# A graph network kernel on one core: edge loads ahead of the weights, node products with both parts of x first, counts and edge sums ahead of the nodes

## The chip, the cores and the metric

One core of one Trainium2 chip. The metric is the device time of one execution in microseconds (us). The program runs alone; the granted TensorE clock was 1.00 over the whole profiled execution.

## The reference

128 nodes with 768 features, 2048 edges with 256 features. Two graph layers follow each other; the change touches only the start of the first. Cut to that:

```python
h = jnp.maximum(_layernorm(x, axis=-1), 0.0)
nodes = h @ Wn.T + bn
edge_proj = edge_attr @ We.T + be
for l in range(3):
    msgs = nodes[src] + nodes[dst] + edge_proj
    agg = segment_sum(msgs, dst, num_segments=n)
    h = jnp.concatenate([nodes, agg], -1) @ W1[l].T + b1[l]
    h = relu(layernorm(h, ln_g[l], ln_b[l]))
    nodes = h @ W2[l].T + b2[l] + nodes
# then attention over the nodes (Wqkv, Wo), x + ..., and a graph attention layer
```

Since `dst` has only 128 values, the sums over edges are products with matrices of zeros and ones: the edge features summed by target are `ef_sumT`, and the number of edges from node to node is the 128x128 matrix `countT`.

## The kernel before

Everything is written by hand: each engine has one list of instructions, run in order, with semaphores between the lists.

**Precision.** A float32 weight block is used as two parts in a format that TensorE takes in one pass: ScalarE copies it rounded into `w_hi` (`high`, L799), VectorE subtracts that from the block into `w_lo` (`low`, L1042). Activations are split in the same way (`hT_hi`, `hT_lo`). A product is three sets of passes: high by high (L380), high x by low weights (L383), low x by high weights (L389). A job is three 128-row chunks of weights against one half of the outputs; a weight group of 1152 KB holds two jobs. `hi_ready`, `lo_ready` and `job_used` count jobs. There are four job buffers, and eight slots in the ring for groups.

**The start, by engine.** SyncE issues all large loads in one queue: indices, edge features in four loads (`EF_LOADS`, four tiles of 128 edges each), `x` after the first, weight group 0 ahead of the last edge load, and group 1. Then it waits for `bias_split`, issues nine transfers that spread the split biases into rows (`brow`, L318), then `We` (L321), then the other groups as slots come free. ScalarE's queue loads the biases and the small constants (L744, L745; `cols`, `attn`, `W`).

VectorE fills `pick` and `brow`, turns the indices to floats, makes the sixteen target rows `oh_dst` (L981), splits the biases into three parts (L987 to L990), takes the statistics of `x` and normalises it (L993 to L1006), makes the sixteen source rows `oh_srcb` (L1016), copies the counts and then makes low parts.

ScalarE takes the square root for the norm (L749), copies the target rows to bfloat16 (`oh_dstb`, L806), takes the relu of the transposed `xhat` three times over (`turned_relus`, L757 to L768), and then makes high parts.

TensorE runs 46 matmuls of ones until data is there, the edge sums of eight tiles (`edge_features`, L429, four instructions a tile), the six transposes of `xhat` (`xhat_turn`, L412), the sums of four more tiles, the counts (L541), those of the last four tiles, and then `nodes_product(0, 0)`. This takes four jobs, half and part of x by turns. Between them stand `turn_counts` (the transposed counts and `v = W^T a`, L490 to L493), `nodes_shift` (the bias rows, L370), `edges_product` (`We` against the edge sums, L504 and L505) and `nodes_turn` (the transposes of the new nodes). VectorE takes `degree`, `mask` and four small vectors out of what `turn_counts` left (L1059 to L1066, the last counted by `vlr_ready`), and `edges_product` waits for these since it writes the same banks.

GpSimd makes constants, and fills a buffer when the edge sums are done.

The functions as they stand:

Of the kernel before, what the change touches and what calls it, by code (L numbers as in the profile page):

```python
# [33 lines left out]
FW = 2 * DH1 + 2  # L34
EF_PAD = 48
EF_ROWS = [(b - a) * DE + EF_PAD for a, b in zip(EF_LOADS, EF_LOADS[1:])]
EPS = 1e-5
# [27 lines left out]
def build(nc, x, idx, ef, wstream, we, wo, biases, small_in, out):  # L65
    ctx = ExitStack()
    with ctx:
# [3 lines left out]
        def sem(name):  # L71
            return ctx.enter_context(nc.semaphore(name))
# [135 lines left out]
        onehot_f, onehot_b = sem("onehot_f"), sem("onehot_b")  # L208
        bias_split = sem("bias_split")
        brow_zero, pick_ready = sem("brow_zero"), sem("pick_ready")  # L210
# [85 lines left out]
        def _(sp):  # L296
# [6 lines left out]
            for i in range(4):  # L303
                es = slice(EF_LOADS[i], EF_LOADS[i + 1])
                sp.dma_start(ef_sb[:, es, :], edge_rows(i)).then_inc(in_ef[i], 16)
                if i == 0:
                    sp.dma_start(x_sb[:], x).then_inc(in_x, 16)
                if i == 2:
                    load(0)
            for g in range(1, G_N):  # L310
                load(g)
            sp.wait_ge(bias_split, 1)
            sp.wait_ge(brow_zero, 1)
            r = 0
            for i, rows in enumerate(((L + 1) * C, (L + 1) * C, L * C)):
# [4 lines left out]
                r += rows  # L320
            sp.dma_start(we_sb[:], we).then_inc(in_we, 16)  # L321
            for g in range(G_N, GROUPS):
# [12 lines left out]
        def _(pool):  # L335
# [12 lines left out]
            pool.wait_ge(consts, 3)  # L348
            nc.gpsimd.tensor_copy(identb[:], ident[:]).then_inc(identb_ready, 1)

            pool.wait_ge(ef_psum, 1)
# [7 lines left out]
        def _(pe):  # L359
# [96 lines left out]
            def nodes_product(ver, j0):  # L456

                def passes_hi(half, part):
                    products_hi(banks[2 + half], j0 + 2 * part + half,
                                [hT_hi[:, part * HC + i, :] for i in range(HC)],  # L460
                                hT_hi_ready, C * ver + part * HC, start=ver == 0 and part == 0)

# [4 lines left out]

                if ver == 0:
                    passes_hi(0, 0)
                    passes_hi(1, 0)  # L470
                    turn_counts()
                    nodes_shift(0)
                else:
                    first_chunks(ver, j0)
                passes_lo(0, 0)
                passes_lo(1, 0)
                passes_hi(0, 1)
                passes_lo(0, 1)
                if ver == 0:
                    edges_product()  # L480
                passes_hi(1, 1)
                nodes_turn(ver, 0)
                passes_lo(1, 1)

            def turn_counts():
# [47 lines left out]

            edge_features(range(0, ET // 2))
            pe.wait_ge(consts, 3)
            xhat_turn(0)
            edge_features(range(ET // 2, ET - 4))

# [3 lines left out]
            mm.then_inc(count_psum, 1)  # L542
            edge_features(range(ET - 4, ET)).then_inc(ef_psum, 1)
            nodes_product(0, 0)

# [197 lines left out]
        def _(act):  # L743
            act.dma_start(bias_sb[:], biases).then_inc(in_bias, 16)  # L744
            act.dma_start(small[:], small_in).then_inc(in_small, 16)  # L745

            def std_of(n):
                act.wait_ge(stats_ready, n + 1)
                nc.scalar.activation(std[:], mv[:, 1:2], ACT.Sqrt, bias=eps[:]).then_inc(std_ready, 1)  # L749
# [53 lines left out]
            nc.scalar.activation(spare[:], eps[:], ACT.Sqrt)  # L803
            act.wait_ge(onehot_f, 4)
            std_of(0)
            nc.scalar.copy(oh_dstb[:], oh_dst[:]).then_inc(onehot_b, 1)  # L806
            turned_relus(0)
# [153 lines left out]
        def _(dve):  # L961
# [8 lines left out]
            V = nc.vector  # L970

            V.memset(pick[:], 0.0).then_inc(pick_ready, 1)
            V.memset(brow[:], 0.0).then_inc(brow_zero, 1)
            dve.wait_ge(pick_ready, 1)
            for i in range(3):
                V.memset(pick[32 * i:32 * i + 3, i, :], 1.0).then_inc(pick_ready, 1)
            dve.wait_ge(in_idx, 16)
# [7 lines left out]

            dve.wait_ge(in_bias, 16)
            link(V.tensor_copy(bias_p[:, 0, :], bias_sb[:]))  # L987
            link(V.tensor_tensor(bias_r[:, 0, :], bias_sb[:], bias_p[:, 0, :], ALU.subtract))
            link(V.tensor_copy(bias_p[:, 1, :], bias_r[:, 0, :]))
            V.tensor_tensor(bias_p[:, 2, :], bias_r[:, 0, :], bias_p[:, 1, :], ALU.subtract).then_inc(bias_split, 1)  # L990

# [22 lines left out]
            normalise(0, [x_sb[:, 0:HF], x_sb[:, HF:D]])  # L1014
            for j in range(ET):
                ins = V.tensor_scalar(oh_srcb[:, j, :], iota[:], idxf[:, 0, j:j + 1], None, ALU.is_equal)  # L1016
            ins.then_inc(onehot_b, 1)

# [25 lines left out]
            def hT_low(n, part):  # L1044
# [4 lines left out]
                                ALU.subtract).then_inc(hT_lo_ready, 1)  # L1049

            dve.wait_ge(count_psum, 1)
            V.tensor_copy(countT[:], banks[6][:, 0:128]).then_inc(count_ready, 1)
            low(0)
            low(1)
            hT_low(0, 0)
            low(2)
            hT_low(0, 1)
            dve.wait_ge(vlr_psum, 1)
# [269 lines left out]
```

## Time and profile before

| | |
|---|---|
| time, median of 3 runs | 155.18 us (154.93 to 155.33) |
| the profiled execution | 154.97 us, span 153.2 us |
| busy: TensorE matmuls, weight loads | 145.2 us, 131.2 us |
| busy: VectorE, ScalarE, GpSimd | 130.0, 112.1, 3.8 us |
| granted TensorE clock | 1.00 throughout |
| moved | 37.13 MB, mean 242 GB/s |

The span is from the first to the last instruction of the profiled execution; some 1.8 us lie around it. TensorE has two rows in the profile, its matmuls (PE) and the loads of the stationary operand (PEld), which run beside the matmul ahead. The ends of matmuls are modelled and overlap the next ones, so starts are the safer reading. In a row of the timeline stand the start, the time to the end of the merged instructions, the engine and line, and in brackets the idle time ahead of it with what ended it.

### The profile page before, as it was taken

What the parts mean: (1) busy time and instruction counts of PE and PEld (TensorE: products, weight loads), DVE (VectorE), ACT (ScalarE), POOL (GpSimd) and SP (SyncE); (2) the same over time, 40 slices, a digit from 0 to 9 for tenths busy, and PEclk for the clock granted to TensorE, in tenths of its full rate; (3) what the DMA queues carried; (4) which work ended last, traced back from release to release, by engine and by line L of the source; (5) the groups of instructions that cost most, each with busy time, mean ns of one, the idle gap of its engine ahead of it and who ended that gap; (6) DMA issues with size and microseconds to landing.
All of it is one profiled execution on the core that took longest, in us unless ns stands there. A gap on an engine that the chain in (4) does not pass through costs nothing.

```text
span 153.2 us, 2637 instructions
## 1 busy us (share of the span) xinstructions
PE 145.2 (95%) x968; PEld 131.2 (86%) x971; DVE 130.0 (85%) x226; ACT 112.1 (73%) x210; POOL 3.8 (2%) x16
## 2 busy tenths in 40 slices
PE   6999999999999999999999999999999999989980
PEld 6988999898879898869989887999999999969870
DVE  6986797999889799988979988969795997877584
ACT  3059624997598799779699759689679597638972
POOL 6000300000000000000000000000000000000000
PEclk9999999999999999999999999999999999999999
DMA  4999899999999999994896893096000000000002
GB/s 125 402 421 383 248 431 428 425 414 424 424 423 421 416 424 421 421 416 139 306 322 231 322 416 156 0 327 291 4 0 2 0 0 4 0 0 0 0 4 103
DMA packets 5858, 37.13 MB, mean 242 GB/s; under 512 B 1044, under 2 KB 1622, under 8 KB 2390
## 3 DMA queue, kind: packets, MB, share of 16 engines
q1 hardware_dynamic: 5625, 36.77, 60.7%
q10 hardware_dynamic: 221, 0.20, 0.4%
q8 instruction: 8, 0.13, 0.4%
q14 instruction: 4, 0.03, 0.1%
HBM read 36.52 MB, written 0.39 MB: 241 GB/s over the span
## 4 chain that ended last, share of the span: by engine, by line
PE 76%; DVE 13%; ACT 7%; issue 2%; ACTq 0%; DVEq 0%
PE bank L389 19%; PE bank L380 17%; PE bank L383 17%; PE bank L524 3%; DVE xhat L1006 3%; PE bank L412 2%; ACT shared L929 2%; DVE shared L981 2%; ACT shared L920 2%; DVE stats L993 2%; PE bank L613 2%; PE bank L418 2%; DVE shared L1016 2%; PE bank L370 2%; ACT ring L939 2%
## 5 line engine op out<-in xcount | busy, mean ns | idle before, releaser
L1042 DVE TENSOR_TENSOR w_lo<-ring,w_hi 128x1152 fp32r<-128x1152 f32 (+2 forms) x52 | 69.0, 1351 | 5.3 <-ACT w_hi L799 5.2
L799 ACT CAST w_hi<-ring 128x1152 fp32r<-128x1152 f32 (+2 forms) x52 | 58.8, 1159 | 8.9 <-PE bank L389 5.3
L389 PE MATMUL bank<-w_hi,aggT_lo 128*128 128x384 f32 (+2 forms) x90 | 20.7, 345 | 0.0
L380 PE MATMUL bank<-w_hi,nodesT_hi 128*128 128x384 f32 (+2 forms) x78 | 19.5, 357 | 0.1
L383 PE MATMUL bank<-w_lo,nodesT_hi 128*128 128x384 f32 (+2 forms) x78 | 17.8, 336 | 0.0
L389 PE MATMUL bank<-w_hi,nodesT_lo 128*128 128x384 f32 (+2 forms) x78 | 17.8, 336 | 0.0
L380 PE MATMUL bank<-w_hi,aggT_hi 128*128 128x384 f32 (+2 forms) x72 | 17.0, 344 | 0.0
L383 PE MATMUL bank<-w_lo,aggT_hi 128*128 128x384 f32 (+2 forms) x72 | 16.6, 338 | 0.0
L389 PEld LDWEIGHTS bank<-w_hi,aggT_lo 128*128 128x128 f32 x90 | 15.0, 189 | 1.1
L383 PEld LDWEIGHTS bank<-w_lo,nodesT_hi 128*128 128x128 f32 x78 | 13.3, 188 | 1.0
L389 PEld LDWEIGHTS bank<-w_hi,nodesT_lo 128*128 128x128 f32 x78 | 13.4, 188 | 0.7
L380 PEld LDWEIGHTS bank<-w_hi,nodesT_hi 128*128 128x128 f32 x78 | 12.9, 190 | 1.3 <-ACT nodesT_hi L860 0.4
L383 PEld LDWEIGHTS bank<-w_lo,aggT_hi 128*128 128x128 f32 x72 | 12.2, 189 | 1.1 <-DVE w_lo L1042 0.5
L380 PEld LDWEIGHTS bank<-w_hi,aggT_hi 128*128 128x128 f32 x72 | 12.1, 189 | 1.1
L749 ACT ACTIVATE std<-mv,eps 128x1 f32<-128x1 f32 x5 | 1.5, 294 | 11.5 <-DVE mv L996 11.5
L400 PEld LDWEIGHTS bank<-ones 128*128 128x128 bf16 x82 | 7.1, 127 | 2.5 <-POOL ones L338 1.3
L400 PE MATMUL bank<-ones 128*128 128x128 bf16 x82 | 7.8, 272 | 1.3 <-POOL ones L338 1.3
L777 ACT CAST nodesT_hi<-bank 128x384 fp32r<-128x384 f32 x8 | 3.8, 480 | 5.5 <-PE bank L418 5.5
L429 PE MATMUL bank<-shared 128*128 128x128 f32 x64 | 7.8, 278 | 0.0
L429 PEld LDWEIGHTS bank<-shared 128*128 128x128 f32 x64 | 7.5, 194 | 0.0
L412 PE MATMUL bank<-ident,xhat 128*128 128x128 f32 x30 | 5.9, 290 | 1.2 <-DVE xhat L1006 0.8
L759 ACT ACTIVATE hT<-bank,small 128x128 f32<-128x128 f32 x18 | 6.6, 473 | 0.0
(145 smaller groups left out, 225.5 us busy)
## 6 DMA issues: line engine op xcount, KB each, us to landing
ring<-wstream SPq DMA_DIRECT2D x26, 1152.0 KB, 10.2
ring<-wo SPq DMA_DIRECT2D x1, 2304.0 KB, 8.6
shared<-ef SPq DMA_DIRECT2D x4, 512.0 KB, 6.0
we_sb<-we SPq DMA_DIRECT2D x1, 768.0 KB, 4.6
x_sb<-x SPq DMA_DIRECT2D x1, 384.0 KB, 4.8
out<-ring SPq DMA_DIRECT2D x3, 128.0 KB, 1.7
small<-small_in ACTq DMA_DIRECT2D x1, 161.0 KB, 3.9
brow<-bias_p SPq DMA_DIRECT2D x6, 6.0 KB
```

What stands on the lines that cost most here:

```text
L380: pe.matmul(out, his[i], high_part(j)[:, i, :], start=start and i == 0, stop=False)
L383: pe.matmul(out, his[i], low_part(j)[:, i, :], start=False, stop=False)
L389: mm = pe.matmul(bank[:, 0:width(j)], los[i], high_part(j)[:, i, :], start=False, stop=stop and i == JU - 1)
L400: pe.matmul(banks[bank][:, 0:128], ones[:], ones[:], start=True, stop=True)
L412: mm = pe.transpose(turned(n, c)[1], xhat[:, c * 128:(c + 1) * 128], ident[:])
L429: mm = pe.matmul(banks[k][:, 0:128], ef_sb[:, j, k * 128:(k + 1) * 128], oh_dst[:, j, :], start=j == 0, stop=j == ET - 1)
L524: mm = pe.matmul(banks[6 + half][:, c % HC * 128:(c % HC + 1) * 128], nodes[:, c * 128:(c + 1) * 128], mixT[:], start=True, stop=True)
L759: nc.scalar.activation(out[:, c, :], src, ACT.Relu, scale=cols[:, l, c:c + 1], bias=cols[:, L + l, c:c + 1]).then_inc(done, 1)
L777: nc.scalar.copy(nodesT_hi[:, half * HC:(half + 1) * HC, :], bank3(4 + half, HC)).then_inc(nodesT_hi_ready, 1)
L799: nc.scalar.copy(high_part(j), loaded(j)).then_inc(hi_ready, 1)
L1006: ins = V.tensor_scalar(xhat[:, at:end], src[:, at - first:end - first], mv[:, 0:1], rstd[:, 0:1], ALU.subtract, ALU.mult)
L1042: V.tensor_tensor(low_part(j), loaded(j), high_part(j).bitcast(F32), ALU.subtract).then_inc(lo_ready, 1)
```

## The change

All edge loads go ahead of the weights, and `We` goes ahead of the bias transfers. The small constants are issued by GpSimd once edge load 1 is down, no longer by ScalarE. The bias split moves from VectorE to GpSimd, with semaphores between its steps. VectorE makes four source rows ahead of the statistics and twelve behind, and fills `pick` behind them. ScalarE copies the target rows ahead of the square root. TensorE takes ten edge tiles, the transposes, six edge tiles and then the counts. For version 0, `first_nodes` takes the place of `nodes_product`: each high weight job meets the high and the low part of x, and the low weights follow later; the bias rows move behind the first high job of part 1. VectorE's order of low parts follows that.

```diff
@@ sync
                 sp.dma_start(ef_sb[:, es, :], edge_rows(i)).then_inc(in_ef[i], 16)
                 if i == 0:
                     sp.dma_start(x_sb[:], x).then_inc(in_x, 16)
-                if i == 2:
-                    load(0)
-            for g in range(1, G_N):
+            for g in range(G_N):
                 load(g)
+            sp.dma_start(we_sb[:], we).then_inc(in_we, 16)
             sp.wait_ge(bias_split, 1)
             sp.wait_ge(brow_zero, 1)
...
-            sp.dma_start(we_sb[:], we).then_inc(in_we, 16)
@@ gpsimd
+            pool.wait_ge(in_bias, 16)
+            pool.wait_ge(onehot_f, 4)
+            nc.gpsimd.tensor_copy(bias_p[:, 0, :], bias_sb[:]).then_inc(bias_step, 1)
+            pool.wait_ge(bias_step, 1)
+            nc.gpsimd.tensor_tensor(bias_r[:, 0, :], bias_sb[:], bias_p[:, 0, :], ALU.subtract).then_inc(bias_step, 1)
+            pool.wait_ge(bias_step, 2)
+            nc.gpsimd.tensor_copy(bias_p[:, 1, :], bias_r[:, 0, :]).then_inc(bias_step, 1)
+            pool.wait_ge(bias_step, 3)
+            nc.gpsimd.tensor_tensor(bias_p[:, 2, :], bias_r[:, 0, :], bias_p[:, 1, :], ALU.subtract).then_inc(bias_split, 1)
+
+            pool.wait_ge(in_ef[1], 16)
+            pool.dma_start(small[:], small_in).then_inc(in_small, 16)
@@ tensor
+            def first_nodes():
+                def weigh_x(half, part, his, weights, last=False):
+                    for i in range(HC):
+                        mm = pe.matmul(banks[2 + half][:, 0:HF], his[:, part * HC + i, :], weights[:, i, :],
+                                       start=False, stop=last and part == 1 and i == HC - 1)
+                    return mm
+                def high_weights(half, part):
+                    j = 2 * part + half
+                    pe.wait_ge(hi_ready, j + 1)
+                    pe.wait_ge(hT_hi_ready, (part + 1) * HC)
+                    for i in range(HC):
+                        pe.matmul(banks[2 + half][:, 0:HF], hT_hi[:, part * HC + i, :], high_part(j)[:, i, :],
+                                  start=part == 0 and i == 0, stop=False)
+                    pe.wait_ge(hT_lo_ready, part + 1)
+                    weigh_x(half, part, hT_lo, high_part(j))
+                def low_weights(half, part):
+                    j = 2 * part + half
+                    pe.wait_ge(lo_ready, j + 1)
+                    weigh_x(half, part, hT_hi, low_part(j), True).then_inc(job_used, 1)
+                high_weights(0, 0)
+                high_weights(1, 0)
+                turn_counts()
+                low_weights(0, 0)
+                low_weights(1, 0)
+                high_weights(0, 1)
+                nodes_shift(0)
+                low_weights(0, 1)
+                edges_product()
+                high_weights(1, 1)
+                nodes_turn(0, 0)
+                low_weights(1, 1)
...
-            edge_features(range(0, ET // 2))
+            edge_features(range(0, TURN_AT))
             pe.wait_ge(consts, 3)
             xhat_turn(0)
-            edge_features(range(ET // 2, ET - 4))
+            edge_features(range(TURN_AT, ET)).then_inc(ef_psum, 1)
...
-            edge_features(range(ET - 4, ET)).then_inc(ef_psum, 1)
-            nodes_product(0, 0)
+            first_nodes()
@@ scalar
-            act.dma_start(small[:], small_in).then_inc(in_small, 16)
...
+            nc.scalar.copy(oh_dstb[:], oh_dst[:]).then_inc(onehot_b, 1)
             std_of(0)
-            nc.scalar.copy(oh_dstb[:], oh_dst[:]).then_inc(onehot_b, 1)
@@ vector
+            V.memset(brow[:], 0.0).then_inc(brow_zero, 1)
             V.memset(pick[:], 0.0).then_inc(pick_ready, 1)
-            V.memset(brow[:], 0.0).then_inc(brow_zero, 1)
-            dve.wait_ge(pick_ready, 1)
-            for i in range(3):
-                V.memset(pick[32 * i:32 * i + 3, i, :], 1.0).then_inc(pick_ready, 1)
...
-            link(V.tensor_copy(bias_p[:, 0, :], bias_sb[:]))
-            link(V.tensor_tensor(bias_r[:, 0, :], bias_sb[:], bias_p[:, 0, :], ALU.subtract))
-            link(V.tensor_copy(bias_p[:, 1, :], bias_r[:, 0, :]))
-            V.tensor_tensor(bias_p[:, 2, :], bias_r[:, 0, :], bias_p[:, 1, :], ALU.subtract).then_inc(bias_split, 1)
+            source_rows(range(0, SRC_FIRST))
...
+            source_rows(range(SRC_FIRST, ET)).then_inc(onehot_b, 1)
+            dve.wait_ge(pick_ready, 1)
+            for i in range(3):
+                V.memset(pick[32 * i:32 * i + 3, i, :], 1.0).then_inc(pick_ready, 1)
...
+            hT_low(0, 0)
+            hT_low(0, 1)
+            low(0)
             dve.wait_ge(count_psum, 1)
             V.tensor_copy(countT[:], banks[6][:, 0:128]).then_inc(count_ready, 1)
-            low(0)
             low(1)
-            hT_low(0, 0)
             low(2)
-            hT_low(0, 1)
```

with `SRC_FIRST = 4` and `TURN_AT = 10`. The branches for version 0 fall out of `nodes_product`.

## Rows read from the trace of the kernel before

**Rows 1.** The page's chain that ended last, shares by engine.
```profile
PE 76%; DVE 13%; ACT 7%; issue 2%; ACTq 0%; DVEq 0%
```

**Rows 2.** Timeline, TensorE's weight loads: start us, us, engine, line, operation.
```profile
6.04 3.78 PEld L429 LDWEIGHTS bank<-shared 128*128 128x128 f32 x32
...
10.32 0.64 PEld L412 LDWEIGHTS bank<-ident,xhat 128*128 128x128 f32 x6 [0.50 <-issue]
...
10.93 1.86 PEld L429 LDWEIGHTS bank<-shared 128*128 128x128 f32 x16
...
13.25 0.90 PEld L541 LDWEIGHTS bank<-shared 128*128 128x128 bf16 x16 [0.46 <-DVE shared L1016]
...
14.11 1.86 PEld L429 LDWEIGHTS bank<-shared 128*128 128x128 f32 x16
...
15.89 0.48 PEld L380 LDWEIGHTS bank<-w_hi,aggT_hi 128*128 128x128 f32 x3
...
17.94 0.14 PEld L490 LDWEIGHTS bank<-ident,countT 128*128 128x128 f32 x1
...
18.86 0.21 PEld L370 LDWEIGHTS bank<-brow,pick 128*128 128x128 bf16 x2
...
19.13 1.05 PEld L389 LDWEIGHTS bank<-w_hi,aggT_lo 128*128 128x128 f32 x6
...
21.75 0.36 PEld L504 LDWEIGHTS bank<-ef_sumT,we_sb 128*128 128x128 f32 x2
...
26.72 0.53 PEld L380 LDWEIGHTS bank<-w_hi,nodesT_hi 128*128 128x128 f32 x3
```

**Rows 3.** Timeline, VectorE, 3 to 22 us.
```profile
3.54 3.22 DVE L981 TENSOR_SCALAR shared<-iota,idxf 128x128 f32<-128x128 bf16 x16
...
7.71 1.15 DVE L993 BATCH_NORM_STATS2 stats<-x_sb 128x6 f32<-128x384 f32 x2
...
9.73 0.87 DVE L1006 TENSOR_SCALAR xhat<-x_sb,mv,rstd 128x384 f32<-128x384 f32 x2
...
10.51 2.69 DVE L1016 TENSOR_SCALAR shared<-iota,idxf 128x128 bf16<-128x128 bf16 x16
...
18.52 1.36 DVE L1042 TENSOR_TENSOR w_lo<-ring,w_hi 128x1152 fp32r<-128x1152 f32 x1 [0.87 <-ACT w_hi L799]
...
20.26 0.28 DVE L1059 COPY degree<-bank 128x128 f32<-128x128 f32 x1
...
21.00 0.17 DVE L1066 COPY w_ft<-bank 64x6 f32<-64x6 f32 x1
```

**Rows 4.** Timeline, ScalarE, 9 to 24 us.
```profile
9.40 1.88 ACT L806 CAST shared<-shared 128x2048 bf16<-128x2048 f32 x1
...
13.29 2.20 ACT L799 CAST w_hi<-ring 128x1152 fp32r<-128x1152 f32 x2
...
22.36 1.47 ACT L799 CAST w_hi<-ring 128x1536 fp32r<-128x1536 f32 x1 [2.82 <-DMA ring<-wstream]
```

**Rows 5.** Timeline, SyncE's issues: weight groups 0 and 1, bias rows.
```profile
3.06 0.44 SPq L300 DMA_DIRECT2D ring<-wstream  x1
...
4.05 0.45 SPq L300 DMA_DIRECT2D ring<-wstream  x1
...
7.82 7.08 SPq L318 DMA_DIRECT2D brow<-bias_p  x9
```

**Rows 6.** DMA issues around 3.2, 4.2 and 15.1 us: KB, us to landing.
```profile
ring<-wstream SPq DMA_DIRECT2D x1, 1152.0 KB, 8.8
...
ring<-wstream SPq DMA_DIRECT2D x1, 1152.0 KB, 13.3
...
we_sb<-we SPq DMA_DIRECT2D x1, 768.0 KB, 4.6
```

**Rows 7.** Stretch 8 to 12 us: length, busy times, clock, DMA share, GB/s.
```profile
8.00:12.00 4.00, 3.66 (x34) 3.48 (x33) 3.47 (x16) 2.80 (x8) 0.00 (x0) 1.00 1.01 424
```

**Rows 8.** Timeline, GpSimd's cast of the identity.
```profile
2.80 0.29 POOL L349 CAST identb<-ident 128x128 bf16<-128x128 f32 x1
```

More of the change, by code:

```diff
@@ L35 @@
 EF_PAD = 48
+SRC_FIRST = 4
+TURN_AT = 10
 EF_ROWS = [(b - a) * DE + EF_PAD for a, b in zip(EF_LOADS, EF_LOADS[1:])]
@@ L208, in build @@
         onehot_f, onehot_b = sem("onehot_f"), sem("onehot_b")
-        bias_split = sem("bias_split")
+        bias_split, bias_step = sem("bias_split"), sem("bias_step")
         brow_zero, pick_ready = sem("brow_zero"), sem("pick_ready")
@@ L460, in passes_hi @@
                                 [hT_hi[:, part * HC + i, :] for i in range(HC)],
-                                hT_hi_ready, C * ver + part * HC, start=ver == 0 and part == 0)
+                                hT_hi_ready, C * ver + part * HC)
                 def passes_lo(half, part):
@@ L466, in passes_lo @@
                                 stop=part == 1)
[L468 to L474, printed above, removed]
+                first_chunks(ver, j0)
                 passes_lo(0, 0)
@@ L478, in nodes_product @@
                 passes_lo(0, 1)
-                if ver == 0:
-                    edges_product()
                 passes_hi(1, 1)
@@ L983, in _, with source_rows @@
                     ins.then_inc(onehot_f, 1)
-            dve.wait_ge(in_bias, 16)
-            link(V.tensor_copy(bias_p[:, 0, :], bias_sb[:]))
-            link(V.tensor_tensor(bias_r[:, 0, :], bias_sb[:], bias_p[:, 0, :], ALU.subtract))
-            link(V.tensor_copy(bias_p[:, 1, :], bias_r[:, 0, :]))
-            V.tensor_tensor(bias_p[:, 2, :], bias_r[:, 0, :], bias_p[:, 1, :], ALU.subtract).then_inc(bias_split, 1)
+            def source_rows(js):
+                for j in js:
+                    ins = V.tensor_scalar(oh_srcb[:, j, :], iota[:], idxf[:, 0, j:j + 1], None, ALU.is_equal)
+                return ins
+            source_rows(range(0, SRC_FIRST))
             def stats_half(half, src):
@@ L1014, in _ @@
             normalise(0, [x_sb[:, 0:HF], x_sb[:, HF:D]])
-            for j in range(ET):
-                ins = V.tensor_scalar(oh_srcb[:, j, :], iota[:], idxf[:, 0, j:j + 1], None, ALU.is_equal)
-            ins.then_inc(onehot_b, 1)
+            source_rows(range(SRC_FIRST, ET)).then_inc(onehot_b, 1)
+            dve.wait_ge(pick_ready, 1)
+            for i in range(3):
+                V.memset(pick[32 * i:32 * i + 3, i, :], 1.0).then_inc(pick_ready, 1)
             def nodesT_low(ver, half):
```

## The prediction

> **What bounds the kernel now.** I read the page's chain first, because it says which engine's work sets the end: TensorE holds three quarters of it and a transfer none [rows 1]. So a change gains only where TensorE stands still, or where something else lets it start earlier. I then went through the timeline of TensorE's weight loads up to the first layer, since each matmul of this kernel has its own load and the loads start when the matmuls can [rows 2]. The reader is to see one stream from 6.04 us on with two holes. The first is 0.50 us before the transposes of xhat at 10.32: the row names no releaser (issue), but their operand is the normalised x of VectorE, made from 9.73 to 10.60 in two pieces [rows 3]. The second is 0.46 us before the counts at 13.25: they wait for VectorE's sixteen source rows, which end at 10.51 + 2.69 = 13.20 [rows 3]. After 13.25 the loads follow each other into the node products at 15.89 and beyond. The whole that could be had here is 0.96 us.
>
> Everything later hangs on this stream: matmul counts do not change, the nodes are read back when the node products end, and the first layer's casts and subtractions on ScalarE and VectorE wait for buffers that TensorE frees. What is saved before the node products is kept if nothing on the way becomes the new wait. So the sum is a walk along the new order.
>
> **VectorE's part.** Its four bias instructions go to GpSimd (they stand between the end of the target rows, 3.54 + 3.22 = 6.76, and the statistics at 7.71 [rows 3]), four source rows come ahead of the statistics, and three small fills of pick go behind. I leave the start of the target rows at 3.54; the fills are gone from ahead of it, but the indices may not be there sooner, so up to half a microsecond more may come free. Target rows end at 6.76, the four source rows cost 4 x 2.69/16 = 0.67, the statistics start at 7.43 instead of 7.71, and the last piece of x is ready at 10.60 - 0.28 = 10.32. ScalarE now copies the target rows (1.88 us [rows 4]) before its square root, not behind it: from 6.80 to 8.68. The statistics end at 7.43 + 1.15 = 8.58 and have yet to be merged, so the copy hides behind them; what it is later than that, x is later too. The twelve other source rows end near 10.32 + 2.02 = 12.3.
>
> **TensorE's part.** Sixteen instructions of the edge sums take 1.86 us, 0.116 each [rows 2]. Ten tiles are 40 of them: 6.04 + 4.64 = 10.68, past the 10.32 at which x is ready: the first hole closes. The transposes take 0.61 (10.32 to 10.93). The other six tiles, 24 x 0.116 = 2.78, end at 14.07, where the counts start; their source rows were ready at 12.3: the second hole closes. The counts take 0.86 (13.25 to 14.11), so the node products could start at 14.93 instead of 15.89. The last four edge tiles are wanted at 10.68 + 0.61 + 8 x 0.116 = 12.2. They now stand ahead of the first weight group in the queue, so they land no later than that group did, 3.06 + 8.8 = 11.86 [rows 5, 6].
>
> **Is ScalarE there in time.** The transposes start 0.36 us later than before (10.68 against 10.32), and so does everything that ScalarE makes of them: the first weight cast starts at 13.29 + 0.36 = 13.65 and the two casts, 1.10 each, end at 14.75 and 15.85 [rows 4]. The first weight group has 512 KB more ahead of it, 1.24 us at the 424 GB/s of that stretch: 11.86 + 1.24 = 13.1, in time for the 13.65 [rows 7]. TensorE wants the first cast at 14.93 and the second after six passes of 0.171 us (twelve take 15.89 to 17.94), at 15.96. Both are there, by 0.18 and 0.11 us. Where they are not, that is the new start.
>
> **The new order of the node products.** The high weights now meet both parts of x (twelve passes, to 16.98), then come the transposed counts (0.92, from 17.94 to 18.86), and only then the low weights. VectorE now makes the low part of x first, then the first low weights: 14.75 + 1.36 = 16.1, then the counts, 0.3, ready by 16.4 for the 16.98. Low weights 2 end at 17.8, wanted at 18.4. The passes are the same in number, so the order costs nothing in itself. Walking on: 17.90 after the counts, 18.93 after six low passes, 19.96 after the six high passes of the second part. There the bias rows are wanted, 1.1 us later than the 18.86 of before. Then 0.27 for them (18.86 to 19.13) and 0.51 for three passes: the edge product could start at 20.74, against 21.75.
>
> **The queues.** On SyncE's queue We (768 KB) now goes ahead of the nine bias transfers, and these ahead of weight group 2. SyncE issues the nine in 7.08 us once the bias split is done (now from 7.82) and the next load after that. On GpSimd the split begins at 6.76, behind the target rows. No row has these four instructions on GpSimd. From below they cost what VectorE took, 0.95 in all; from above I take 0.6 each, twice its cast of 0.29 [rows 8], so 2.4. I take 1.5, nearer to the cast: split at 8.3, last issue done at 15.4, against 14.90 before. Before, the bias rows were down by 18.86, within 3.96 us of the last issue, and We by 14.9 + 4.6 = 19.5. Whatever their order, the same bytes are through the queue by 19.5, which leaves 0.4 us to 19.96. We is then not wanted before 20.74. Group 2 is issued within half a microsecond of before and loses the short pause of the queue ahead of it; its cast came at 22.36 [rows 4] and TensorE reads it in the first layer, from 26.72 [rows 2], so up to a microsecond of lateness there costs nothing. The small constants (161 KB) leave ScalarE's queue and are issued by GpSimd once the second edge load is down; they are wanted at 16.98, and I put their cost at nothing: issued near 8.5, they may take twice the time of the other early loads.
>
> GpSimd reads and writes SBUF beside VectorE here, and the rows before show no such overlap. The Trainium skill (SBUF — State Buffer, Who interferes with whom) says that the two share one pair of ports, held for a whole instruction. VectorE takes the pair in its faster modes or with two inputs from SBUF. By that rule each of GpSimd's four steps can wait out a VectorE instruction, and the sum would become that of the fourth rival below; no run here shows it yet.
>
> **The sum.** Two holes closed, -0.96. From below (least gain) the hand-over from ScalarE at 14.93 and 15.96 has only 0.1 to 0.2 us of slack, and a wake-up after a filled TensorE queue is not the one after a hole: I take off 0.15. So -0.8 us: the profiled execution goes from 154.97 to about 154.2, the span from 153.2 to 152.4. The median of the runs is 0.21 above the profiled execution, so 155.18 - 0.8 = 154.4. A change within 0.3% (0.47 us) can't be told from none here.
>
> **The rivals.**
> 1. *ScalarE becomes the start of the node products.* If the first weight group is held up as the second was, the casts are late: the second, with 1152 KB or 2.78 us behind the edge tiles' landing, would be due near 15.9 and landed at 4.05 + 13.3 = 17.35 [rows 5, 6]. A 1.4 us delay of the first: lands at 14.5, cast to 15.6, gain 0.3: 154.9. Half of such a delay: 154.7. Against it: the first group had no such delay. Chance 0.20, a third of it still over 0.3% faster.
> 2. *The gain is given back at the edge product.* This needs the vectors that VectorE makes after low weights 3, which need group 1. With its landing at 17.35: cast to 18.45, subtraction 1.36 [rows 3] and 0.04 to wake up to 19.85, then from the copy of degree to the last small copy 0.91 as before (20.26 to 21.00 + 0.17 [rows 3]), 20.76. TensorE is there at 20.74: a tie. Each tenth that group 1 lands later is lost: at 17.9 the gain is 0.4 and the time 154.8. Against it: the bias transfers no longer stand right behind this group. Chance 0.13, a quarter of it over 0.3% faster.
> 3. *The change does nothing.* Waits move from VectorE to the queues and the first layer starts as before: 155.2. For it: VectorE is as full in the first layer as TensorE is; against it: its work there waits for TensorE. Chance 0.07.
> 4. *The bias split on GpSimd is late and the change ends slower.* Bias rows land 7.08 + 3.96 = 11.04 us behind the split. The node products wait from a split at 8.9 on, and the whole gain is gone at 19.96 + 0.8 - 11.04 = 9.7; from 10.2 on the kernel is over 0.3% slower. If each of four steps of 0.29 waits out one instruction such as a statistics half (1.15/2 = 0.58), the split is at 6.76 + 3.48 = 10.24, the rows land at 21.3, and the time is 155.18 - 0.8 + 1.3 = 155.7. For it: VectorE is busy all this time. Against it: it would have to meet all four. Chance 0.10.
>
> **How the numbers follow.** The forecast has 0.50, with its own range of 154.1 to 154.6 (gain 1.1 with an earlier start of VectorE's rows, to 0.6). With rival 1 at 0.07 and rival 2 at 0.03 on the faster side, faster is 0.60; rival 1's other 0.13, rival 2's 0.10, rival 3's 0.07 and the mild end of rival 4, 0.01, make 0.31 for the same; slower is 0.09. The range reaches over rivals 1 to 3 and leaves out rival 4 and the thin end below: 153.9 to 155.4.
>
> **What would show it.** No idle ahead of the transposes and of the counts; transposes starting at 10.6 to 10.8; the first pass of the node products at 14.9 to 15.1, the edge product at 20.7 to 21.0, the first layer 0.8 us earlier than 26.7. GpSimd's last bias instruction ends by 8.9; the pass with the bias rows starts without a wait near 20. The prediction is wrong if the first pass waits for ScalarE's cast, if the passes with bias rows wait for a transfer, if the edge product waits for VectorE's copies, or if the first layer's subtractions come late enough that TensorE waits for low weights it did not wait for before.

## The result

| | before | changed |
|---|---|---|
| median of 20 runs | 154.99 us (154.93 to 156.05) | 155.88 us (155.16 to 156.59) |
| profiled execution, its span | 154.97 us, 153.2 us | 155.16 us, 153.0 us |

The ratio is 1.0051, 95% interval 1.0037 to 1.0065: slower by half a per cent, where 0.5% faster was forecast. The profiled execution of the changed kernel is the fastest of its twenty, so its profile understates the loss. It already shows where the time goes. These are TensorE's weight loads after the change, against [rows 2]:

```profile
6.04 4.63 PEld L442 LDWEIGHTS bank<-shared 128*128 128x128 f32 x40
...
10.59 0.69 PEld L425 LDWEIGHTS bank<-ident,xhat 128*128 128x128 f32 x6
...
11.25 2.76 PEld L442 LDWEIGHTS bank<-shared 128*128 128x128 f32 x24
...
13.93 0.99 PEld L585 LDWEIGHTS bank<-shared 128*128 128x128 bf16 x16
...
14.88 0.48 PEld L505 LDWEIGHTS bank<-w_hi,aggT_hi 128*128 128x128 f32 x3
...
16.91 0.14 PEld L534 LDWEIGHTS bank<-ident,countT 128*128 128x128 f32 x1
...
20.88 0.13 PEld L383 LDWEIGHTS bank<-brow,pick 128*128 128x128 bf16 x2 [1.02 <-issue]
21.07 0.52 PEld L495 LDWEIGHTS bank<-w_lo,aggT_hi 128*128 128x128 f32 x3
...
21.58 0.36 PEld L548 LDWEIGHTS bank<-ef_sumT,we_sb 128*128 128x128 f32 x2
...
26.56 0.53 PEld L393 LDWEIGHTS bank<-w_hi,nodesT_hi 128*128 128x128 f32 x3
```

Both holes are gone. The node products start at 14.88 (forecast 14.93) instead of 15.89, the counts are turned at 16.91 (16.98). A microsecond has been gained. Then one hole of 1.02 us stands ahead of the pass with the bias rows: 20.88 instead of 19.86. The edge product starts at 21.58, 0.17 ahead of before, and so does the first layer, 26.56 against 26.72. In this execution the gain was made and, but for 0.17 us, given back on one wait. The matmul row of the same pass names what it waited for, and the chain that ended last, which held no transfer before [rows 1], now runs through it; first the timeline, then two rows of the chain (start, us, what):

```profile
20.91 0.48 PE L383 MATMUL bank<-brow,pick 128*128 128x384 bf16 x2 [0.73 <-DMA brow<-bias_p]
```

```profile
13.72 0.72 SPq L319
14.48 6.29 DMA brow<-bias_p
```

The issue of the last of the nine bias transfers began at 14.48 and the transfer was down 6.29 us later, at 20.77. Before, all nine were down by 18.86 [rows 2, 5]. GpSimd's split and ScalarE's first casts were done when the forecast had them done, or earlier. GpSimd's rows and ScalarE's casts of the first three weight groups, the latter against [rows 4]:

```profile
6.36 0.37 POOL L353 CAST bias_p<-bias_sb 66x128 bf16<-66x128 f32 x1 [3.25 <-DVE shared L1020]
...
6.82 0.42 POOL L355 TENSOR_TENSOR bias_r<-bias_sb,bias_p 66x128 f32<-66x128 f32 x1
...
7.68 0.42 POOL L359 TENSOR_TENSOR bias_p<-bias_r,bias_p 66x128 bf16<-66x128 f32 x1
...
8.04 0.68 POOL L362 DMA_DIRECT2D small<-small_in  x1
8.13 7.07 SPq L319 DMA_DIRECT2D brow<-bias_p  x9
...
13.38 2.21 ACT L841 CAST w_hi<-ring 128x1152 fp32r<-128x1152 f32 x2
...
16.87 2.22 ACT L841 CAST w_hi<-ring 128x1152 fp32r<-128x1152 f32 x2 [0.96 <-DMA ring<-wstream]
...
22.78 1.47 ACT L841 CAST w_hi<-ring 128x1536 fp32r<-128x1536 f32 x1 [3.70 <-DMA ring<-wstream]
```

The split is done at 8.10 (forecast 8.3) and the nine issues at 15.20 (15.4). So it is not the issue that is late but the landing. The page's DMA rows for 12 to 24 us, 0.3 us a slot (busy share in tenths, GB/s), show where the time is. Before:

```profile
DMA  9999999988321491399699999899999798999989
GB/s 427 502 399 430 430 399 430 454 340 206 60 23 15 79 256 42 132 328 369 287 410 379 430 543 369 369 399 461 461 492 492 338 399 369 430 457 461 461 369 430
```

and changed:

```profile
DMA  9999899899999999993592899578899969999999
GB/s 387 445 383 492 369 430 447 369 399 369 410 399 461 399 410 324 377 187 33 68 160 82 328 389 481 154 246 369 369 461 399 492 277 492 430 399 492 461 399 399
```

In both, the rate falls from over 400 GB/s to some 15 to 190: at 15.0 to 17.1 us before, with one slot of 256, and at 17.1 to 18.6 changed. I had read this as a pause for want of work that the new order would fill. But the changed kernel had begun to issue group 2 at 15.24, and the hole is still there, later and 0.6 us shorter. It comes with the bias rows: nine transfers of 24 or 18 pieces of 256 bytes. In `rows_pool`, a kernel below whose rows GpSimd issues, the same row has no slot under 297 GB/s:

```profile
GB/s 399 348 408 403 444 405 399 442 343 381 383 391 331 396 297 384 410 444 381 432 345 463 391 430 399 430 430 461 369 461 430 399 430 399 461 369 461 430 430 399
```

(SyncE issues group 2 at 5.15 us there, so the rows' queue and the time of the next issue changed together.) What the sixteen DMA engines do in the hole is not shown. They are busy for only 3, 5 and 2 tenths of three of its slots, and the 198 pieces of 256 bytes took 4.7 us of engine time together, 0.3 us for each of sixteen.

The packets of the changed kernel's trace also show how the rows can be late when their bytes are not. All 198 pieces had begun by 18.16 us, yet the last of the nine transfers counts as down at 20.77. A transfer is down when sixteen signals have come, 48 for three as TensorE waits for them. Of We's 128 pieces, ahead of the rows in the queue, 124 had begun by 17.32; the last four began one after the other, at 18.40, 18.78, 19.02 and 19.25. That fits one engine that is behind and whose signals for the rows come behind its part of We; the trace does not name the engine of a packet, so this is not shown. Put behind We, the rows come behind its 1.85 us (768 KB at the 424 GB/s of [rows 7]) and behind its latest pieces.

### The profile page after: what moved, and what is told of

It is laid out like the page before. It is cut to its first block, busy times and chain, and to the rows that moved or that the text cites. A ratio compares the mean times of both kernels' runs of the same rounds, so it can differ in the third digit from the quotient of the medians.

```text
span 153.0 us, 2637 instructions
## 1 busy us (share of the span) xinstructions
PE 144.9 (95%) x968; PEld 131.0 (86%) x971; DVE 129.5 (85%) x222; ACT 112.2 (73%) x210; POOL 6.0 (4%) x21
## 4 chain that ended last, share of the span: by engine, by line
PE 71%; DVE 8%; ACT 7%; DMA 5%; SPq 4%; issue 2%; POOL 1%; ACTq 0%; DVEq 0%; POOLq 0%
PE bank L402 18%; PE bank L393 16%; PE bank L396 16%; DMA brow<-bias_p 4%; SPq L319 4%; PE bank L568 3%; PE bank L425 2%; ACT shared L971 2%; DVE shared L1020 2%; ACT shared L962 2%; DVE xhat L1047 2%; PE bank L656 2%; PE bank L383 2%; PE bank L431 2%; ACT ring L981 2%
## 5 line engine op out<-in xcount | busy, mean ns | idle before, releaser
L402 PE MATMUL bank<-w_hi,aggT_lo 128*128 128x384 f32 (+2 forms) x78 | 17.9, 344 | 0.0
L393 PE MATMUL bank<-w_hi,aggT_hi 128*128 128x384 f32 (+2 forms) x60 | 14.0, 342 | 0.0
L402 PEld LDWEIGHTS bank<-w_hi,aggT_lo 128*128 128x128 f32 x78 | 12.9, 189 | 1.1
L396 PE MATMUL bank<-w_lo,aggT_hi 128*128 128x384 f32 (+2 forms) x60 | 13.8, 338 | 0.0
L393 PEld LDWEIGHTS bank<-w_hi,aggT_hi 128*128 128x128 f32 x60 | 10.0, 189 | 1.2
L396 PEld LDWEIGHTS bank<-w_lo,aggT_hi 128*128 128x128 f32 x60 | 10.0, 189 | 1.0 <-DVE w_lo L1084 0.5
L1187 DVE TENSOR_TENSOR w_lo<-ring,w_hi 128x1152 fp32r<-128x1152 f32 x4 | 5.4, 1355 | 1.0 <-ACT w_hi L907 1.0
## 6 DMA issues: line engine op xcount, KB each, us to landing
we_sb<-we SPq DMA_DIRECT2D x1, 768.0 KB, 15.4
```

Of the source, the lines that this page charges most:

```text
L393: pe.matmul(out, his[i], high_part(j)[:, i, :], start=start and i == 0, stop=False)
L396: pe.matmul(out, his[i], low_part(j)[:, i, :], start=False, stop=False)
L402: mm = pe.matmul(bank[:, 0:width(j)], los[i], high_part(j)[:, i, :], start=False, stop=stop and i == JU - 1)
L1187: V.tensor_tensor(low_part(JOBS + k), wo_chunk(k), high_part(JOBS + k).bitcast(F32), ALU.subtract).then_inc(lo_ready, 1)
```

## Experiments

There are eighteen runs, in five batches, each batch on one chip of its own beside the kernel before. Times are medians; the ratio is to the kernel before of the same batch. In the edits below, comments and `...` stand for lines that are left out.

| kernel | edit to the changed kernel | us (range) | ratio (95%) |
|---|---|---|---|
| again | none | 155.79 (155.04 to 156.67) | 1.0045 (1.0023, 1.0066) |
| we_behind | We behind the rows | 154.99 (154.16 to 155.94) | 0.9997 (0.9978, 1.0017) |
| small_act | constants from ScalarE, early | 155.45 (154.27 to 156.11) | 1.0017 (0.9997, 1.0036) |
| shift_last | bias pass behind edge product | 155.19 (154.59 to 156.71) | 1.0001 (0.9986, 1.0016) |
| rows_pool | rows from GpSimd, constants early | 154.33 (154.31 to 154.44) | 0.9942 (0.9926, 0.9957) |
| both_back | We behind, constants early | 154.34 (154.07 to 154.51) | 0.9939 (0.9922, 0.9957) |
| old_tiles | TensorE's old order of tiles | 155.13 (154.48 to 156.74) | 0.9996 (0.9971, 1.0020) |
| before_rows_pool | kernel before, rows from GpSimd | 155.60 (155.14 to 156.05) | 1.0026 (1.0012, 1.0040) |
| small_pool_early | We behind, constants first on GpSimd | 155.17 (154.79 to 155.79) | 1.0005 (0.9990, 1.0021) |
| small_act_late | We behind, constants from ScalarE at 6.3 us | 154.87 (154.16 to 155.35) | 0.9981 (0.9966, 0.9995) |
| we_behind2 | as we_behind | 155.07 (154.41 to 155.60) | 0.9992 (0.9971, 1.0013) |
| again2 | none | 155.10 (154.60 to 155.75) | 1.0002 (0.9985, 1.0019) |
| again3 | none | 155.50 (154.86 to 156.50) | 1.0041 (1.0014, 1.0068) |
| we_behind3 | as we_behind | 155.17 (154.66 to 155.74) | 1.0008 (0.9994, 1.0022) |
| both_back2 | as both_back | 154.49 (154.04 to 155.14) | 0.9961 (0.9945, 0.9976) |
| both_nf | both_back, nodes read back ahead of a cast | 154.46 (153.97 to 155.42) | 0.9964 (0.9944, 0.9984) |
| we_nf | we_behind, nodes read back ahead of a cast | 154.79 (154.31 to 155.90) | 0.9979 (0.9958, 1.0000) |
| we_behind4 | as we_behind | 154.95 (154.33 to 156.06) | 0.9987 (0.9964, 1.0010) |

One row of each profile makes them comparable: the start of the first layer's first pass. The span is 126.3 to 126.6 us more than that in every one of them, from rows_pool (25.98, 152.4) to shift_last (28.37, 154.9). All that differs happens before 29 us.

**First batch: which of the edits costs.** Theories A, B and C are named in the first text, D with `rows_pool`, E and F with `small_pool_early`.

again, the changed kernel itself:

> The changed kernel, nothing edited, for a second profile. Its first profile (155.16 us) was the fastest of 20 executions with median 155.88. Theory A (the bias rows, behind We in SyncE's queue, land late and by an amount that varies): the wait ahead of the pass with the bias rows is longer than the 1.0 us of the first profile by about what the time is above 155.16. Theory B (TensorE's clock is taken down after the new hole): the hole is as before and the granted clock is below full in some stretch behind it. Theory C (the small constants, issued by GpSimd, hold up the transfers): weight group 1 and We land later than in the first profile. All: time 155.5 to 156.2.

we_behind:

```diff
-            sp.dma_start(we_sb[:], we).then_inc(in_we, 16)      # behind load(0), load(1)
+            sp.dma_start(we_sb[:], we).then_inc(in_we, 16)      # behind the nine rows
```

> The changed kernel with We issued behind the nine bias transfers again. Theory A: the bias rows land near 18.9, a microsecond ahead of their pass at 19.9, no wait there, edge product near 20.6 unless We (then near 20.3) is late: 154.0 to 154.3, and little variation. Theory B: the same, if the hole is what costs the clock. Theory C: the queue stays as slow, 155.5 or more.

small_act:

```diff
-            pool.wait_ge(in_ef[1], 16)
-            pool.dma_start(small[:], small_in).then_inc(in_small, 16)
+            act.dma_start(small[:], small_in).then_inc(in_small, 16)   # behind biases
```

> The changed kernel with the small constants issued by ScalarE at the start again, We still ahead of the bias rows. Theory A: no change beyond 0.3 us, 155.5 to 156.0. Theory B: no change. Theory C: the bias rows land a microsecond or more earlier and the time falls to 154.5 or less.

shift_last:

```diff
-                nodes_shift(0)
-                low_weights(0, 1)
                 edges_product()
+                nodes_shift(0)
+                low_weights(0, 1)
```

> The changed kernel with the pass of the bias rows behind the edge product, the transfers untouched. The edge product wants the small vectors near 20.3, so 0.4 us of waiting stands at 19.9, then 2.7 us of edge product, and the bias pass comes near 23.0, two microseconds behind their landing at 20.8. Theory A: gain of 0.6 or so against the changed kernel's best and more against its median: 154.4 to 154.8. Theory B: as A if the hole costs the clock. Theory C (transfers slow in themselves, weight groups too): 155.3 or more, the wait moves to a weight group.

The second profile of the changed kernel (156.53 us) is one of its longer executions. A matmul row and a weight load row of its start, and the clock row of its page:

```profile
8.61 2.92 PE L442 MATMUL bank<-shared 128*128 128x128 f32 x24 [0.84 <-DMA shared<-ef]
```

```profile
22.48 0.13 PEld L383 LDWEIGHTS bank<-brow,pick 128*128 128x128 bf16 x2 [1.95 <-issue]
```

```profile
PEclk9999999999999999999999999999999999999996
```

The wait for the rows is 1.95 us, and a second edge load was late as well. A 9 in the clock row is 90% or more; taken by stretches, the granted clock was 1.00 up to 150 us, and the last slice is lower where TensorE has next to nothing left to do: theory B falls. We behind the rows took 0.80 us off, more than the spread, and in its profile the rows pass starts at once: theory A is shown for this batch. Its fastest run, 154.16, is where the forecast lay, but its median is far above. The constants alone took 0.34 us off, with intervals that overlap. With the bias pass moved, the median is 155.19, above the 154.4 to 154.8 of theory A; the profile (156.71, its slowest run) waits 1.26 us at the edge product and 1.1 us for weight group 1 instead. In this execution late transfers were paid elsewhere.

The waits of the later profiles bear theory A out one by one. With the rows in SyncE's queue behind We, TensorE waits for them: 1.95, 1.31 and 1.79 us in `again` to `again3`, 0.66 in `small_act`, 1.39 in `old_tiles`. With We behind the rows, in ten profiles, the load of that pass stands 0.16 or 0.17 us behind the one ahead of it and no transfer is waited for.

**Second batch: what if both go back.**

rows_pool, with the constants as in small_act:

```diff
-            sp.wait_ge(bias_split, 1)
-            sp.wait_ge(brow_zero, 1)
...
+            pool.wait_ge(bias_split, 1)
+            pool.wait_ge(brow_zero, 1)
...
-                    sp.dma_start(brow[...], bias_p[r:r + rows, p, :]).then_inc(in_brow[i], 16)
+                    pool.dma_start(brow[...], bias_p[r:r + rows, p, :]).then_inc(in_brow[i], 16)
```

> The changed kernel with the nine bias transfers issued by GpSimd, so that they stand in another queue than the weights, and the small constants issued by ScalarE at the start. Theory A (what is lost is the bias rows' place behind We in one queue): GpSimd issues them from about 8.1 us on, they land before 18 us beside the weights, SyncE's queue has no pause, so We, group 1 and group 2 land earlier too: no wait for rows, edge product near 20.6, time 154.2 or less, little variation. Theory D (once TensorE's two holes are closed, any late transfer of the start is paid in full, whichever it is): the time varies as much as that of the changed kernel, 154.2 at best with a median of 154.7 or more, and profiles show waits on edge loads, group 1 or group 2.

both_back is we_behind and small_act together:

> The changed kernel with We behind the bias rows again and the small constants issued by ScalarE at the start. Theory A: 154.2 to 154.6. Theory D: as the kernel with only We moved, 154.2 at best and a median near 155.0. Were GpSimd's transfer a cause of its own, this would be faster than that kernel by 0.3 us or more.

old_tiles has eight edge tiles, the transposes, four tiles, the counts, four tiles:

> The changed kernel with TensorE's order of edge tiles and counts as before: eight tiles, transposes, four tiles, counts, four tiles; all else as changed. With VectorE's rows earlier by 0.9 us the hole ahead of the transposes is nearly closed anyway. Theory A: the wait for the bias rows hides the difference, 155.6 to 155.9, as the changed kernel. Theory D: holes of the old order would take up late edge loads, so the time is equal or 0.1 to 0.3 less, 155.4 to 155.7.

before_rows_pool has the first edit above, in the kernel before:

> The kernel before with one edit: the nine bias transfers issued by GpSimd. The rows were on time there. Theory A: no change, 154.9 to 155.1, since TensorE is what sets the start. Theory D: no change either, and the same small variation as the kernel before. If a transfer was what set its start after all, it would be faster by 0.3 us or more.

With both put back the time is 154.34 us, 0.6% below the kernel before and within 0.1 of the forecast 154.4. In its profile the rows pass starts at once, and the first layer at 26.10 against 26.72:

```profile
15.25 0.47 PEld L503 LDWEIGHTS bank<-w_hi,aggT_hi 128*128 128x128 f32 x3
...
20.43 0.12 PEld L381 LDWEIGHTS bank<-brow,pick 128*128 128x128 bf16 x2 [0.16 <-issue]
...
21.12 0.37 PEld L546 LDWEIGHTS bank<-ef_sumT,we_sb 128*128 128x128 f32 x2
...
26.10 0.53 PEld L391 LDWEIGHTS bank<-w_hi,nodesT_hi 128*128 128x128 f32 x3
```

Rows issued by GpSimd are no better than rows ahead of We (154.33), and were down only at 19.64 where I had expected 18. In the kernel before they are worse, which I had not expected either. There the rows are wanted near 18.9 and the pass starts at 19.85:

```profile
6.04 4.10 PEld L430 LDWEIGHTS bank<-shared 128*128 128x128 f32 x32
10.32 0.64 PEld L413 LDWEIGHTS bank<-ident,xhat 128*128 128x128 f32 x6 [0.18 <-issue]
...
19.85 0.13 PEld L371 LDWEIGHTS bank<-brow,pick 128*128 128x128 bf16 x2 [0.91 <-issue]
```

So late rows are paid in full in the other kernel too: 0.9 us of waiting, 0.9 us of span (154.1), in one of its longest executions; the median rose by 0.48. But this is not their place behind We, since they stand in another queue: down at 19.74 here, they come about as late as in rows_pool, early enough for the new order's pass and too late for the old one's. The first two rows show something else. An edge load was 0.3 us late here (32 loads in 4.10 instead of 3.78 us), and the transposes start at 10.32 all the same: the hole ahead of them took it up. In both_back the 40 loads took 5.00 us instead of 4.63, and the transposes start at 10.96 instead of 10.59: with no hole it is paid in full. The old order of tiles had no changed kernel beside it in its batch, so its 0.9996 says nothing firm on theory D.

**Third batch: the constants, their time or their queue.**

small_pool_early (on the base both_back):

```diff
+            pool.dma_start(small[:], small_in).then_inc(in_small, 16)   # GpSimd's first instruction
-            act.dma_start(small[:], small_in).then_inc(in_small, 16)
```

> We behind the bias rows, and the small constants issued by GpSimd as its first instruction. The base is the kernel with both transfers put back (154.34, tight), against the one in which only We is put back (154.99, 154.16 to 155.94). Theory E (what costs is the time at which the constants are sent: they fall among the weights, whose last engine then comes late): as the base, 154.2 to 154.5, tight, unless GpSimd's longer issue holds up the fills and ident. Theory F (what costs is GpSimd's queue, whenever it is used): median near 155.0 and scattered.

small_act_late (on the same base):

```diff
-            act.dma_start(small[:], small_in).then_inc(in_small, 16)   # at ScalarE's start
...
             nc.scalar.copy(oh_dstb[:], oh_dst[:]).then_inc(onehot_b, 1)
+            act.dma_start(small[:], small_in).then_inc(in_small, 16)
```

> We behind the bias rows, and the small constants issued by ScalarE behind its copy of the target rows, near 8 us, so at GpSimd's time in ScalarE's queue. Theory E: median near 155.0, scattered, group 1 or 2 late. Theory F: 154.2 to 154.6, tight.

> The kernel with only We put back once more, for a second profile. Both theories: 154.7 to 155.2 with a scatter above 0.5 us; the profile shows which transfer TensorE or ScalarE waited for. Theory F further expects the constants' own landing at 14 us or later, 6 us or more behind their issue.

> The changed kernel once more, for a third profile. 155.4 to 156.2. The wait ahead of the bias rows is 1.0 us or more and accounts for what the time is above 154.2, together with any wait on an edge load.

The first is spoilt. Its issue took 0.68 us on GpSimd and put off the fill of `ones`, on which TensorE's first matmul waits: the edge sums started at 7.24 instead of 6.04. It tells nothing of the queue. The second points to the time and not the queue: sent at 6.26 us from ScalarE's queue, the constants cost nearly as they did from GpSimd's, ratio 0.9981 beside 0.9992, against 0.9939 and 0.9961 for the kernels with early constants. Those ran in other batches, and its interval (0.9966 to 0.9995) overlaps that of the second of them (0.9945 to 0.9976), so this is not shown. The changed kernel's ratio was 1.000 here and 1.004 to 1.005 in the other batches, with a wait for rows of 1.31 us in the profile, and the kernel with We put back was only 0.03 us below it (155.07 and 155.10), though its own profile has no wait for the rows; that profile waits 1.84 us for an edge load instead. So what We's place costs in the median is not the same in every batch; whether the chip or chance makes the difference is open. The parts had to be timed beside each other.

**Fourth batch: the parts beside each other on one chip.**

> The changed kernel on one chip with the three below. Its ratio to the kernel before was 1.005, 1.0045 and 1.000 so far. Both theories: 155.0 to 156.0, slowest of the four.

> Only We put back. Theory A: 0.4 to 1.0 us below the changed kernel beside it; the rest, up to the best of the four, is what the late constants cost.

> We and the constants put back. Theory A with E: 154.2 to 154.5 on this chip too, at least 0.4 us below the kernel with only We put back. If the difference between these two was one of chips, they come out alike, within 0.2 us.

both_nf:

```diff
-            high(J_N)
             nodes_out(0, 0)
+            high(J_N)
```

> We and the constants put back, and ScalarE reads the first half of the nodes back ahead of its cast of weight group 2, not behind it. The turn of the nodes then no longer hangs on that group's landing. 154.0 to 154.4: equal to the kernel without this edit where group 2 is on time, less where it is late, and never a wait of the turn for the nodes.

155.50, then 155.17 with We back, then 154.49 with the constants back too. So the constants cost 0.68 us here, clear of the spread, and We 0.33, with intervals that overlap; the two together cost 1.01, clear again. In the first batch We was 0.80 and the constants, with We still ahead, 0.34. One wait may partly hide the other where rows and constants are both late; no run shows that. The nodes read back earlier change nothing (154.46 beside 154.49). The profile of we_behind3 shows where late constants go:

```profile
21.40 0.30 PEld L548 LDWEIGHTS bank<-ef_sumT,we_sb 128*128 128x128 f32 x2 [0.39 <-issue]
...
25.70 0.31 PEld L431 LDWEIGHTS bank<-ident,nodes 128*128 128x128 f32 x3 [0.62 <-ACT nodes L815]
```

```profile
17.92 2.22 ACT L841 CAST w_hi<-ring 128x1152 fp32r<-128x1152 f32 x2 [1.50 <-DMA ring<-wstream]
...
23.79 1.48 ACT L841 CAST w_hi<-ring 128x1536 fp32r<-128x1536 f32 x1 [3.65 <-DMA ring<-wstream]
...
25.17 0.47 ACT L815 COPY nodes<-bank 128x384 f32<-128x384 f32 x1
```

The edge product starts 3.48 us behind the start of the cast of group 1: 17.92 and 21.40 here, 17.68 and 21.16, 17.40 and 20.88, 17.78 and 21.27 in three other profiles with late constants. This is the path of the second rival, which had 3.41 us from group 1's landing to the edge product. And the nodes are read back only behind the cast of group 2, which began at 23.79 instead of 22.36 [rows 4]; TensorE's turn waits 0.62 us for it.

**Fifth batch: is that second wait all of it.** we_nf is we_behind with the edit of both_nf.

> Only We put back (the constants still late, from GpSimd), and ScalarE reads the first half of the nodes back ahead of its cast of group 2. If the late constants cost through group 2 and the read-back, this takes 0.5 to 0.6 us off the kernel beside it, the size of TensorE's wait for the nodes in three profiles, and the wait is gone. If they cost through other transfers (edge loads, group 1), the wait goes but the time stays within 0.2 us.

> Only We put back, beside it on the same chip: 154.8 to 155.3, with the wait of the turn for the nodes of 0.5 us or more in the profile.

154.79 against 154.95: inside the spread of both. The read-back now stands at 21.55, and the turn no longer waits; the kernel beside it waited only 0.20 us this time. So this wait is at most a part of the cost. The 0.68 us are shown as a cost; how they split over edge loads, group 1 and group 2 stays open. Nor is it shown why group 1 lands later: the cast of it began at 17.27 to 17.39 us in the three profiles with We behind and early constants, and at 17.40 to 18.34 in the six with late ones (small_pool_early left out).

## Why the prediction was wrong

- **TensorE's walk: right.** In the first profile: start of the transposes 10.59 (10.68), node products 14.88 (14.93), counts turned 16.91 (16.98), rows wanted at 19.86 (19.96). Kernels that keep this and drop the two moved transfers give 0.9939 and 0.9961 of the time before, 0.78 and 0.55 us less where 0.8 was forecast. ScalarE's casts, the first at 13.38, held nothing up there; in `again3` the cast of group 1 held TensorE up by 0.15 us.
- **The bias split on GpSimd: right, by a little luck.** It took 1.74 us (1.5 was taken) but began at 6.36 and not 6.76, and so ended at 8.10 (8.3). The fourth rival ended on the right side, at nearly the right time (155.7), for a wrong reason: its lateness was to come from the split. The Trainium skill (SBUF — State Buffer, Who interferes with whom) lets a GpSimd step that reads SBUF wait for a VectorE instruction that runs in a two-port mode or has two inputs in SBUF; the statistics halves, by which the rival was priced, have one. Beside GpSimd's steps the two halves took 1.14 us against 1.15 [rows 3], and no GpSimd step was over 0.42, so this trace shows no such wait.
- **The queue: wrong, and it decides.** The step was "whatever their order, the same bytes are through the queue by 19.5". The rows landed at 20.77 in the fastest execution, and TensorE waited 1.02, 1.31, 1.79 and 1.95 us for them in four profiles of the changed kernel. TensorE waits for the last signal of each transfer, and in these traces that came later behind We than ahead of it. Nor are bytes the measure for small pieces: with the 50 KB of rows in SyncE's queue its rate is down for 1.5 us or more, behind We as ahead of it. The prediction's own term, 11.04 us from the split to the rows, was 12.67 (8.10 to 20.77), and it was taken from a kernel with nothing of We's in front. We's 1.85 us was to be added to the 18.86 by which they had been down: 20.7, with 19.96 wanted. From the same rows the forecast gain of 0.8 would have shrunk to nearly nothing.
- **The small constants "at nothing": wrong.** I asked only when they themselves are wanted. Sent late they cost 0.68 us beside the same kernel with early constants; that they push back other transfers which are wanted too is the likely way, but which ones is open.
- **The second rival, at 0.13, was real** in four of the profiles with late constants; its price, 154.8 us, was near the mark. I had tied it to the order in the queue. In the changed kernel's own first profile group 1 was not late (cast at 16.87).
- **The spread was not thought of.** The changed kernel varies by over a microsecond from run to run where the kernel before mostly stays within 0.4. Its two holes of half a microsecond took up a late edge load, and a start without holes pays it, as two profiles above show. That this makes the spread is not shown: `rows_pool` has no holes either, and its five runs lie within 0.13 us.

## What to carry to other kernels

Before moving a transfer, write down for every transfer behind it when it is wanted and by how much it was early; here the rows could be counted on for 1.1 us of slack (down by 18.86, wanted at 19.96) and got 1.85 us put ahead of them. Price transfers of many small pieces by when their signals come and by what the GB/s of the trace do around them, not by bytes. And holes on the bounding engine can take up late loads: closing them paid (154.3 to 154.5 us here) only when the loads kept their place.

## What the runs showed of the hardware

- Nine transfers of 6.0 or 4.5 KB in pieces of 256 bytes took 0.79 us each to issue from SyncE (7.07 us), against 0.44 for a load of 1152 KB. With them in SyncE's queue the rate fell from over 400 GB/s to between 15 and 190 for 1.5 us; issued by GpSimd, 4.86 us for the nine, it stayed above 290.
- The issue of the constants took 0.68 us of GpSimd; as its first instruction it put TensorE's edge sums off by 1.2 us.
- In the changed kernel the last of the rows' 198 pieces began at 18.16 us, and the last signal came at 20.77.
- In the four profiles of the changed kernel TensorE's first edge sum started at 6.04, 5.71, 6.05 and 5.34 us, behind the same 46 matmuls of ones, at full granted clock.
